# Cross-attention on one core: block 1's mask rows written by VectorE, and the last two blocks written out with a third scores buffer, x added on TensorE and the last quad of heads in two halves

**Profile.** One profiled execution on the slowest core, in us unless ns is written; L12 is line 12 of the kernel. 1 busy time (PEld: TensorE's weight loads), 2 busy tenths in 40 slices (PEclk: granted clock), 3 DMA queues, 4 the chain that ended last, 5 costly groups with the idle time before them and its releaser, 6 DMA issues.

```text
span 190.4 us, 3486 instructions
## 1 busy us (share of the span) xinstructions
PE 160.2 (84%) x1208; PEld 86.2 (45%) x1208; DVE 138.4 (73%) x300; ACT 100.7 (53%) x133; POOL 104.9 (55%) x128
## 2 busy tenths in 40 slices
PE   7697939798869999999999999999899898977300
PEld 7454515343324466445544554564455363534200
DVE  1775533875856669788978897798989965685993
ACT  3242144634544664666755875587577679473400
POOL 6002441434544371349597959664744946858990
PEclk9999996999988999999999999999999999999955
DMA  5959988746989985873596664747350051020115
GB/s 174 358 152 159 284 210 237 220 121 114 275 218 229 232 205 149 246 233 102 161 280 176 186 195 131 204 129 218 135 201 0 3 179 46 6 104 0 54 56 220
DMA packets 23083, 31.42 MB, mean 165 GB/s; under 512 B 3459, under 2 KB 18611, under 8 KB 23067
## 3 DMA queue, kind: packets, MB, share of 16 engines
q1 hardware_dynamic: 22234, 29.98, 55.4%
q10 hardware_dynamic: 832, 1.23, 2.0%
HBM read 11.28 MB, written 4.19 MB: 81 GB/s over the span
## 4 chain that ended last, share of the span: by engine, by line
PE 61%; DVE 13%; DMA 12%; ACT 4%; issue 4%; POOL 2%; SPq 1%; DVEq 1%; POOLq 0%; ACTq 0%
PE pv_ps L818 14%; PE work_ps L828 13%; PE work_ps L761 11%; PE scores_ps L809 11%; PE max_ps L782 8%; DVE neg_max L599 4%; DMA R<-neg_max_t 4%; DMA x_t<-in_x_cols 3%; DMA R<-first_max_t 3%; DMA R<-q 2%; DVE ctx_q L607 2%; ACT probs L496 2%; POOL y L366 1%; ACT not_full L450 1%; DVE var_eps_last L723 1%
## 5 line engine op out<-in xcount | busy, mean ns | idle before, releaser
L496 ACT ACTIVATE probs<-scores_ps 77x1024 f32<-77x1024 f32 x64 | 64.6, 1017 | 47.6 <-PE scores_ps L809 42.3
L599 DVE TENSOR_REDUCE neg_max<-max_ps 128x6 f16<-128x462 f32 (+1 forms) x84 | 45.6, 566 | 13.9 <-PE max_ps L782 13.8
L809 PE MATMUL scores_ps<-R,kb 126*77 126x512 f16 x128 | 39.7, 394 | 3.7 <-DMA R<-first_max_t 1.9
L782 PEld LDWEIGHTS max_ps<-kb,R 125*128 125x128 f16 x512 | 27.1, 100 | 34.3 <-DVE neg_max L599 16.9
L339 POOL TENSOR_TENSOR q<-q 128x512 f16<-128x512 f32 x14 | 16.2, 1155 | 43.6 <-ACT q L457 43.6
L818 PE MATMUL pv_ps<-probs,v_all 77*32 77x512 f32 x256 | 34.3, 608 | 4.2 <-ACT probs L496 3.5
L782 PE MATMUL max_ps<-kb,R 125*128 125x77 f16 x512 | 32.8, 202 | 3.4 <-DVE neg_max L599 2.5
L346 POOL TENSOR_TENSOR ctx_n<-ctx_q,rden 128x256 f32<-128x256 f32 x32 | 20.1, 628 | 21.9 <-DVE rden L609 21.8
L607 DVE STREAM_TRANSPOSE ctx_q<-pv_ps 128x512 f32<-128x512 f32 x32 | 22.8, 711 | 10.1 <-PE pv_ps L818 9.7
L828 PE MATMUL work_ps<-wo_t,ctx_e 128*128 128x256 f32 x112 | 26.9, 382 | 0.0
L761 PE MATMUL work_ps<-x_t,wq_t 128*128 128x512 f32 x48 | 24.6, 635 | 0.4
(11 more groups left out here) (70 smaller groups left out, 143.6 us busy)
## 6 DMA issues: line engine op xcount, KB each, us to landing
R<-mask_t SPq DMA_DIRECT2D x14, 616.0 KB
R<-q SPq DMA_DIRECT2D x48, 128.0 KB
x_t<-in_x_cols SPq DMA_DIRECT2D x8, 512.0 KB, 6.7
y<-in_x SPq DMA_DIRECT2D x8, 512.0 KB, 4.7
out<-y SPq DMA_DIRECT2D x7, 512.0 KB, 2.6
mask_i<-in_mask_cols SPq DMA_DIRECT2D x8, 154.0 KB
out<-y SPq DMA_DIRECT2D x2, 256.0 KB, 2.9
kb<-k SPq DMA_DIRECT2D x12, 38.5 KB, 3.3
```

The costliest lines, as they stand in the source:

```text
L496: nc.scalar.activation(probs[:, s, :, :], scores_ps[s % 2][0:KEYS, :, :], ACT.Exp).then_inc(exp_done, 1)
L599: nc.vector.tensor_reduce(to[:, t, lo:hi], max_ps[u % 2][:, 0:(hi - lo) * KEYS].rearrange("p (h k) -> p h k", k=KEYS), AX.X, ALU.max, nega ...
L782: last = nc.tensor.matmul(max_ps[u % 2][:, (h - lo) * KEYS:(h - lo + 1) * KEYS], R[m % R_RING][0:MAX_ROW, h, t * P:(t + 1) * P], kb[0:MAX_ ...
L809: last = nc.tensor.matmul(scores_ps[s % 2][0:KEYS, i, :], kb[:, 2 * s + i, n // PER_BATCH, :], R[n % R_RING][:, 2 * s + i, :], start=True, ...
```

**Starting point.**

| | before |
|---|---|
| median of 3 runs | 192.54 us (192.52 to 193.17) |
| profiled execution: its own time / its span | 192.26 us / 190.4 us |
| busy share PE / DVE / ACT / POOL | 84% / 73% / 53% / 55% |
| chain that ended last, by engine | PE 61%, DVE 13%, DMA 12%, ACT 4%, issue 4%, POOL 2% |
| PE busy between 62 and 152 us | 87.54 of 90.00 us |
| DVE's two copies of block 0's mask rows | 7.64 to 9.99 us (2.35 us) |

**Task.**

```python
def _L0_xattn_ref(query, key, value, mask, W_Q, W_K, W_V, W_O, gamma, beta):
    residual = query                       # x: (4, 1024, 256); key = value = ctx: (4, 77, 256)
    q = _split_heads(query, W_Q)           # 16 heads of 16
    k = _split_heads(key, W_K)
    v = _split_heads(value, W_V)
    scores = jnp.einsum('bhqd,bhkd->bhqk', q, k) / np.sqrt(D_K)
    scores = jnp.where(mask[:, None, :, :] == 1, jnp.float32(-1000000000.0), scores)
    p = jax.nn.softmax(scores, axis=-1)
    ctx = jnp.einsum('bhqk,bhkd->bhqd', p, v)
    concat = ctx.transpose(0, 2, 1, 3).reshape(B, S, D_MODEL)
    out = jnp.einsum('bsd,ed->bse', concat, W_O) + residual
    mu = jnp.mean(out, axis=-1, keepdims=True)
    var = jnp.mean((out - mu) ** 2, axis=-1, keepdims=True)
    return (out - mu) * jax.lax.rsqrt(var + LN_EPS) * gamma + beta
```

**Patch.** The mask rows of block 1 are copied into R by DVE from mask_t, as those of block 0 are, and their two DMAs are gone; copy_tail(1, 0) moves into block 0's step 1, and the loads of x for block 0, of gamma and of beta are issued later. From the last two steps of block 6 on, the scores use three buffers; the third is the pair of banks in which the maxima were computed. The steps of block 7 are written out in an order of their own on PE and DVE. In its last quad the values product and DVE's work on it go by two halves of 256 queries, and the division is done by DVE. The x of the last block is added by a product with an identity on TensorE into the bank of the output projection, the layer norm reads that bank, and the last store is issued by ACT. The statistics of the layer norm have two sets of buffers in place of one, and POOL's and ACT's work for blocks 4 to 6 is reordered, with one addition of beta on DVE.

```diff
@@ -63,8 +64,7 @@
 
 def loaded_R(m):
 
-    loads = LOADS_R * (m // R_RING + 1)
-    return 16 * (loads - LOADS_R + FIRST_LOADS_R if m % R_RING == 0 else loads)
+    return 16 * (LOADS_R * (m // R_RING + 1) - (m % R_RING < SPREAD))
 
 
 def nm_at(n):
@@ -95,6 +95,15 @@
     return units[:before], units[before:]
 
 
+
+THIRD_FROM = PAIRS * (BLOCKS - 2) + NM_AT + 2
+
+
+def scores_buffer(k):
+
+    return (k % 2, 2) if k < THIRD_FROM else ((k - THIRD_FROM + 2) % 3, 3)
+
+
 def cross_attention(nc, x, x_cols, ctx_cols, mask_cols, w_q, w_k, w_v, w_o, gamma, beta, out):
     stack = ExitStack()
     with stack:
@@ -115,6 +124,7 @@
         beta_sb = sb("beta_sb", [P, D])
 
         ident16 = sb("ident16", [P, P], F16)
+        ident32 = sb("ident32", [P, P])
         ones16 = sb("ones16", [KEYS, P], F16)
...
@@ -156,17 +166,21 @@
         warm_sb = sb("warm_sb", [P, 2])
 
         scores_ps = [ps(f"scores_ps{i}", [P, 2, BLOCK]) for i in range(2)]
-        max_ps = [ps(f"max_ps{i}", [P, BLOCK]) for i in range(2)]
+        max_all = ps("max_ps", [P, 2, BLOCK])
+        max_ps = [max_all[:, i, :] for i in range(2)]
+        scores_ps.append(max_all)
         pv_ps = ps("pv_ps", [P, BLOCK])
         work_ps = ps("work_ps", [P, BLOCK])
-        max16 = max_ps[0][:, :].bitcast(F16)
+        max16 = max_all[:, 0, :].bitcast(F16)
         pv16 = pv_ps[:, :].bitcast(F16)
 
         k_ps = [max_ps[0][:, 0:PAIR_KEYS], max_ps[1][:, 0:PAIR_KEYS],
                 work_ps[:, 0:PAIR_KEYS], work_ps[:, PAIR_KEYS:2 * PAIR_KEYS]]
         k_second = work_ps[:, 0:2 * PAIR_KEYS].rearrange("p (e c) -> p e c", e=HALVES)
         q_ps = [[scores_ps[m][:, e, :] for e in range(HALVES)] for m in (0, 1)]
-        last_ps = [max_ps[0][:, 0:D], max_ps[1][:, 0:D], scores_ps[0][:, 0, 0:D], scores_ps[0][:, 1, 0:D]]
+        last_ps = [scores_ps[0][:, 0, 0:D], scores_ps[0][:, 1, 0:D], work_ps[:, 0:D], scores_ps[1][:, 0, 0:D]]
+
+        last_pv = [pv_ps[:, 0:BLOCK // 2], scores_ps[1][:, 1, 0:BLOCK // 2]]
 
         s_wq, s_wk, s_wv, s_wo, s_ctx, s_gb = (sem(f"s_{c}") for c in ("wq", "wk", "wv", "wo", "ctx", "gb"))
...
@@ -274,30 +288,32 @@
             load_q(0, 0)
             load_q(0, 1)
             load_mask_i(2)
-            load_mask(1, 0)
-            load_mask(1, 1)
+            load_mask_i(3)
             load_xt(2)
             load_q(1, 0)
             load_k(1, 0)
             load_k(1, 1)
             load_q(1, 1)
-            load_mask_i(3)
             load_xt(3)
             for e in range(HALVES):
                 load_mask(2, e)
             for e in range(HALVES):
                 load_q(2, e)
-            for w, to in ((gamma, gamma_sb), (beta, beta_sb)):
-                sp.dma_start(to[:, :], w.rearrange("(a d) -> a d", a=1).to_broadcast([P, D])).then_inc(s_gb, 16)
 
             for n in range(N):
                 if 1 <= n and n + 2 < N:
                     load_mask(n + 2, 1)
                     load_q(n + 2, 1)
+                if n == 1:
+                    load_x(0)
                 if n + 4 < N:
                     load_mask_i(n + 4)
                     load_xt(n + 4)
-                load_x(n)
+                if n >= 1:
+                    load_x(n)
+                if n == 1:
+                    for w, to in ((gamma, gamma_sb), (beta, beta_sb)):
+                        sp.dma_start(to[:, :], w.rearrange("(a d) -> a d", a=1).to_broadcast([P, D])).then_inc(s_gb, 16)
                 if n + 3 < N:
                     load_mask(n + 3, 0)
                     load_q(n + 3, 0)
@@ -305,10 +321,6 @@
                     store_y(n - 3)
             store_y(N - 3)
             store_y(N - 2)
-            for half in range(2):
-                sp.wait_ge(last_shifted, half + 1)
-                sp.dma_start(out_rows[:, N - 1, 2 * half:2 * half + 2, :], y[(N - 1) % Y_RING][:, 2 * half:2 * half + 2, :]
-                             ).then_inc(s_y[(N - 1) % Y_RING], 16)
             for i in range(Y_RING):
                 uses = (N - 1 - i) // Y_RING + 1
...
@@ -425,17 +438,46 @@
                 norm(n, 2)
                 if n >= 2:
                     times_gamma(n - 2, 0)
+
+            norm(N - 4, 3)
+            times_gamma(N - 6, 1)
+            plus_beta(N - 6, 0)
...
+            norm(N - 3, 3)
+            times_gamma(N - 5, 1)
+            plus_beta(N - 5, 0)
+            norm(N - 2, 0)
+            plus_beta(N - 5, 1)
+            moments(N - 4)
+            norm(N - 2, 1)
+            times_gamma(N - 4, 0)
+            norm(N - 2, 2)
+            times_gamma(N - 4, 1)
+            plus_beta(N - 4, 0)
+
+            norm(N - 2, 3)
+            moments(N - 3)
+            norm(N - 1, 0)
+            plus_beta(N - 4, 1)
+            times_gamma(N - 3, 0)
+            norm(N - 1, 1)
             times_gamma(N - 3, 1)
-            norm(N - 1, 3)
+            norm(N - 1, 2)
+
             moments(N - 2)
-            for half in range(2):
-                plus_beta(N - 3, half)
             for half in range(2):
                 times_gamma(N - 2, half)
             for half in range(2):
                 two = slice(2 * half, 2 * half + 2)
                 pool.wait_ge(last_ve, half + 1)
                 nc.gpsimd.tensor_tensor(rstd_last[:, two], var_eps_last[:, two], minus_half[:, two], ALU.pow).then_inc(last_rstd, 1)
+            for half in range(2):
                 plus_beta(N - 2, half)
 
...
@@ -545,11 +589,16 @@
                             q_hi(n + 3, 1)
                     if s == nm_at(n) and n + 1 < N:
                         turn_max(n + 1)
-                    if s in (6, 7) and n >= 2:
-                        for t in (2 * (s - 6), 2 * (s - 6) + 1):
+                    at = {N - 2: 5, N - 1: 3}.get(n, 6)
+                    if s in (at, at + 1) and n >= 2:
+                        for t in (2 * (s - at), 2 * (s - at) + 1):
                             apply(n - 2, t)
             for t in range(TILES):
                 apply(N - 2, t)
+            for half in range(2):
+                act.wait_ge(last_shifted, half + 1)
+                act.dma_start(out_rows[:, N - 1, 2 * half:2 * half + 2, :], y[(N - 1) % Y_RING][:, 2 * half:2 * half + 2, :]
+                              ).then_inc(s_y[(N - 1) % Y_RING], 16)
 
 
...
+                if half == 0 and m > 1:
+                    dve.wait_ge(ve_ready, 2 * (m - 1))
                 for t in (2 * half, 2 * half + 1):
                     dve.wait_ge(bn_ready, TILES * m + t + 1)
-                    nc.vector.bn_aggr(mean_var[:, t, :], bn[:, t, :]).then_inc(mv_ready, 1)
+                    nc.vector.bn_aggr(mean_var[:, m % 2, t, :], bn[:, m % 2, t, :]).then_inc(mv_ready, 1)
...
+            def turn_last(half):
+                chunks = slice(half * CHUNKS // 2, (half + 1) * CHUNKS // 2)
+                m, t = N - 1, QUADS - 1
+                dve.wait_ge(pv_done, QUADS * m + t + half + 1)
+                dve.wait_ge(ctx_normed, QUADS * m + t)
+                nc.vector.transpose(ctx_q[:, t % 2, chunks, :], last_pv[half]).then_inc(pv_turned, 1)
+                dve.wait_ge(pv_turned, QUADS * m + t + half + 1)
+                nc.vector.reciprocal(rden[:, t % 2, chunks], ctx_q[:, t % 2, chunks, DK]).then_inc(rden_ready, 1)
+                dve.wait_ge(rden_ready, QUADS * m + t + half + 1)
+                nc.vector.tensor_tensor(ctx_n[:, 1, chunks, DK:2 * DK], ctx_q[:, t % 2, chunks, 0:DK],
+                                        rden[:, t % 2, chunks].unsqueeze(2).to_broadcast([P, CHUNKS // 2, DK]),
+                                        ALU.mult).then_inc(ctx_normed, 1)
+                dve.wait_ge(ctx_normed, QUADS * m + t + half + 1)
+                nc.vector.transpose(ctx_e[m % 2][:, 1, half * BLOCK // 2:(half + 1) * BLOCK // 2], ctx_n[:, 1, chunks, :]
+                                    ).then_inc(ctx_e_ready, 1)
 
...
+                                      mask_t[m][:, :].unsqueeze(1).to_broadcast([KEYS, PER_HALF, BLOCK])).then_inc(first_mask, 1)
 
             nc.vector.memset(warm_sb[:, 1:2], 0.0)
             eq(0)
@@ -649,16 +719,17 @@
             mask_product(0)
             k_lo(0)
             k_lo(1)
-            spread_mask(0)
-            spread_mask(1)
+            spread_mask(0, 0)
+            spread_mask(0, 1)
             q_scale(0, 0, q_ps[0][0])
             eq(1)
             q_lo(0, 0)
             q_scale(0, 1, q_ps[0][1])
             q_lo(0, 1)
             mask_product(1)
-            copy_tail(1, 0, 8)
+            spread_mask(1, 0)
             q_scale(1, 0, q_ps[1][0])
+            spread_mask(1, 1)
             k_lo_second()
             for u in range(TILES):
                 reduce_max(0, u)
@@ -668,25 +739,24 @@
             reduce_max(0, TILES + 2)
             reduce_max(0, TILES + 3)
 
-            for n in range(N):
-                last = n == N - 1
+            for n in range(N - 1):
                 for s in range(STEPS):
                     before, behind = split_units(n, s)
```

(189 more changed lines are left out.)

15 lines of the change are left out of this document (7 added, 8 removed).

**After the run.** Run time went down by 4.3%.

The changed kernel takes 184.00 us (median of 4 executions, 183.16 to 188.72) beside 192.53 us (191.66 to 193.17) before: a ratio of 0.957, 95% interval 0.949 to 0.966. On another chip it took 184.84 us beside 192.39 us: 0.966, interval 0.957 to 0.974. The first profiled execution of the changed kernel took 188.72 us, with TensorE at half clock for a while in the start-up; the profile shown here is another, from the second chip, of 184.37 us.

What follows compares the result with a forecast made beforehand. PE, busy for 87.54 of 90 us between 62 and 152 us, was left alone; gains lay at the start-up, last two blocks and tail: 2.5 + 1.5 + 4.5 = 8.5 us, so 192.5 - 8.5 = 184.0 us, range 180.5 to 188.0.

Steps and rivals of the forecast that it cites:

- Start-up: Start of the kernel: two transfers of maxima wait behind R's loads, each lands 1 to 2 us sooner; 2.5 us saved.
- the sum: Whole kernel: 2.5 us at the start, 1.5 us in the last two blocks, 4.5 us at the end; 8.5 us saved.
- Last two blocks: Blocks 6 and 7: a third buffer lets PE run on and reordered engine lists feed it; 1.5 us saved.
- the 2.4 us: From 158 to 172 us: PE busy for 11.6 of 14 us, the rest waits between scores and exponentials.
- Tail: End of the kernel: POOL's division and DVE's four additions of x leave the chain, halves overlap the projection; 4.5 us saved.
- The shorter list on DVE: End of the kernel: DVE's list from the last values product falls from 15 us to some 10.5.
- the forecast reason that POOL's work for block 6 comes earlier: End of the kernel: subtract-and-multiply steps, 1.54 us for two beside a busy POOL, should shrink as that work moves forward.
- The idea that the halves let the projection begin early: End of the kernel: the projection can begin under the second half's work; no size of its own.
- the reciprocal roots behind two gamma products on POOL: End of the kernel: the last roots stand behind these products and may hold the end back; no size of its own.
- The strongest way to a slower kernel: DVE's block 1 copies delay the first maxima by 2.35 us, values turns wait for POOL: 194 us; slower given 0.03.
- The other half of it: End of the kernel: DVE's written-out order makes turns of the values wait for POOL's gamma products, eating the tail's gain.

Runs made afterwards that it cites:

- the start-up part alone: Block 1's mask copies on DVE and the later loads of x for block 0, gamma and beta, added to the kernel before: 188.16 us, ratio 0.982.

**Why the prediction was right, and where it missed.**

The forecast was 184.0 us and 184.00 us was measured, but that close an agreement is luck: one term was 1.7 us too small and another 2.3 us too large, and the profiles compared below differ by 7.8 us, not by the 8.5 us of the medians. The outcome has two causes of about equal size, the start-up with 4.2 us (3.0 us of them TensorE's clock) and the tail with 4.4 us. The last two blocks lost 0.8 us. The marks used are ACT's copies of a block's turned maxima.

**Start-up: 2.5 us forecast from transfers that land sooner; 4.2 us measured, 1.2 us of them from the transfers and 3.0 us from the clock.** The forecast was that small transfers of maxima waited behind the bulk loads of R and would land 1 to 2 us sooner each. With the start-up part alone the kernel took 188.16 us beside 192.39 us, so the gain is this part's. The first transfer did land sooner: it took 5.78 us in the chain before and has left it, with the first scores at 26.20 us in place of 28.02 us, 1.8 us. The second did not land sooner after its issue, but 0.6 us later (6.69 and 7.31 us), though the DMA share beside it fell (0.97 from 47 to 54 us before, 0.80 from 44 to 51 us now). It only starts earlier. So the transfers bring 1.2 us, half of the forecast, and a wait behind R's loads is not shown for the second.

What the sum put at nothing is TensorE's clock. In the kernel before, TensorE was busy for 0.93 of the 4 us up to 28 us, and the granted clock of the next 4 us was 0.57; a second idle time, up to 54 us, was followed by 0.69. The levels are 2.4 and 1.2 GHz, and these are mixtures of them. Behind the first wait, the stretch from the first scores to the last copy of block 0's maxima took 6.36 us (28.02 to 34.38 us) and takes 4.83 us (26.20 to 31.03 us). Behind the second, the stretch from the landing of block 1's maxima to the turned maxima of block 2 took 12.93 us and takes 11.43 us. That is 1.5 us each, and it is the clock's: with products of zeros put into these waits of the kernel before, and no transfer shorter, both stretches went to full clock and took 4.88 and 11.43 us. That run reached the turned maxima of block 2 only 2.0 us earlier (66.91 to 64.93 us), as its two transfers took 0.4 and 0.6 us longer.

That the clock is where the traces differ shows in the changed kernel itself. Two of its executions had spans of 186.9 and 182.6 us; 4.3 us of the difference lie ahead of the turned maxima of block 2, where the slower one has windows of 4 us at 0.70, 0.50 and 0.76 of full clock and the other none. From the landing of block 1's maxima to the turned maxima of block 2 every profile at full clock takes 11.43 us; the kernel before took 12.93 us, the slower execution 14.57 us. The change makes the half clock rarer and does not rule it out. All 19 executions of the kernel before that were timed beside it had a mean granted clock of 0.968 or less, while the same tail with a full clock in the start-up gave 0.975 in the profiled execution; of nine listed executions of the changed kernel six had 0.992 or more. The Trainium skill, "TensorE: Matmul & The Clock Gate", Part 1, says that the throttled state is the default and activity releases it, and that the same kernel varies from run to run; the trace agrees, with 0.57 behind an idle wait and 1.00 once that wait was filled, and with the two spans of one kernel above.

On the queues: the 6 KB of maxima were issued by ACT and took 5.78 us while R's loads, issued by SP, kept the DMA share at 0.98 (20 to 24 us). The Trainium skill, "DMA: Bandwidth & Descriptors", section "Issuing engines are not separate DMA queues", says that transfers from either run on the same 16 engines; the trace agrees. In the changed kernel the share between 24 and 28 us is 0.36 instead of 0.86, and this transfer has landed by 26.20 us.

**Last two blocks: wrong, 1.5 us of gain forecast and 0.8 us of loss measured.** The step that failed was to count the 2.4 us in which TensorE idled between 158 and 172 us as waits that a third buffer of scores and a reordered list on each engine would remove. In the trace of the kernel before, the two idle times that make up the 2.4 us stand ahead of values products and end with an exponential:

```profile
161.25 1.07 PE L818 MATMUL pv_ps<-probs,v_all 77*32 77x512 f32 x8 [0.68 <-ACT probs L496]
...
172.04 1.07 PE L818 MATMUL pv_ps<-probs,v_all 77*32 77x512 f32 x8 [1.74 <-ACT probs L496]
```

The larger one is the wait for the very last exponential, behind which no scores are left to write, and TensorE never idled ahead of a product of scores there. With two buffers in place of three, all else changed, the stretch from the turned maxima of block 6 to the last exponential was 0.56 us longer: that is what the third buffer gives. The reordering of block 6 cost more. It moves an output projection, residuals and statistics forward in block 6, ahead of scores and maxima that were on the path. At the first of these spots a reduction of maxima on DVE stands behind the statistics and TensorE waits 0.85 us for it; the projection then stands ahead of the next scores, and ACT waits 2.06 and 1.36 us for scores. The maxima of block 7 are turned 17.38 us after those of block 6, and were 15.33 us. With block 6 put back in its former order that interval was 15.33 us again, and the stretch 34.81 us, 1.1 us shorter than in the changed kernel and 0.3 us shorter than before. So the loss is block 6's order, shown; which of the pieces moved in it cost how much, and how block 7's new order divides into gains and losses, was not tried.

**Tail: 4.5 us forecast and 4.4 us measured** (18.42 to 14.02 us from the last exponential to the end, and 14.01 us with only the last blocks and the tail changed). The shorter list on DVE is the gain, as forecast. From the last exponential to DVE's last instruction it was 15.05 us and is 9.92 us, where some 10.5 us were forecast; from there to the end it was 3.37 us and is 4.10 us, so 0.7 of 5.1 us are given back. From the first of the last statistics (before: the first addition of x) to DVE's last instruction it was 10.53 us and is 5.76 us. The four additions of x, 1.4 us of it, are gone. The four subtract-and-multiply steps took 2.68 us and take 1.84 us, but not for the forecast reason that POOL's work for block 6 comes earlier: POOL is in its gamma products (172.73 to 175.23 us) while the first two take 0.44 us each. They now read and write PSUM, which may be why; that was not tried apart. The four last steps took 2.67 us and take 1.80 us. A larger item was in no forecast, the two additions of epsilon to 128x2 variances, 2.1 us before and 0.3 us now. Before, then in the changed kernel:

```profile
178.19 1.20 DVE L723 TENSOR_SCALAR var_eps_last<-mean_var_last 128x2 f32<-128x2 f32 x1
...
180.96 0.88 DVE L723 TENSOR_SCALAR var_eps_last<-mean_var_last 128x2 f32<-128x2 f32 x1
```

```profile
173.92 0.17 DVE L801 TENSOR_SCALAR var_eps_last<-mean_var_last 128x2 f32<-128x2 f32 x1
...
175.99 0.17 DVE L801 TENSOR_SCALAR var_eps_last<-mean_var_last 128x2 f32<-128x2 f32 x1
```

The two before ended at 179.39 and 181.84 us, within 0.03 us of the end of POOL's additions of beta (179.37 us) and gamma products (181.81 us). Whether DVE was held by them was not tried.

The idea that the halves let the projection begin early brought little: from the last exponential to that first instruction it was 4.52 us and is 4.16 us, though the hop to POOL is gone as well. For the part given back at the very end the forecast named the reciprocal roots behind two gamma products on POOL. They do stand there, but DVE did not wait for them; what ends late is POOL's own list, of which the roots are one item. The chain that ended last in the changed kernel:

```profile
172.73 2.50 POOL y L379 x2
175.23 0.65 POOL rstd_last L479
...
176.93 2.45 POOL y L385 x2
```

It is block 6 that ends the kernel: its gamma products, then block 7's roots, then its additions of beta, done at 179.38 us, 0.88 us after DVE has finished block 7, and then its 512 KB store. How much earlier the kernel would end without that list was not tried.

The strongest way to a slower kernel, that DVE's copies delay the first maxima by 2.35 us, did not come about: the first reduction started at 18.26 us, and at 18.20 us before. The other half of it, turns of the values that wait on DVE for gamma products on POOL, did not either: from about 150 us on every wait of DVE in the trace ends with TensorE, 6.8 us in seven waits.

**What to carry to other kernels.**

Where TensorE idles for some microseconds in a start-up, read the granted clock of the stretch behind the wait as well as the wait: here a wait cost its own length and then 1.5 to 3 us more at half clock. Filling it took back the half clock, shortening it both. When work is moved forward to relieve a tail, look at what it is put ahead of: the tail's gain was the same 4.4 us with and without the move in block 6, which cost 1.1 us. And split a forecast at marks that repeat in every trace; a total that agrees to 0.1 us can hold two terms that are off by some 2 us each, and a term that looks right can hold two that cancel.

**What the runs showed beyond expectation.**

With 78 products of zeros put into TensorE's waits in the kernel before, the turned maxima of block 2 came 2.0 us earlier, though both transfers that it waits for took longer. Outside the start-up the executions repeat closely whatever happened ahead: from the turned maxima of block 2 to those of block 6 it took 69.96 us in the kernel before, 69.97 us in both profiled executions of the changed one, and at most 70.13 us in any profile. Nearly all the spread of the times (190.08 to 195.83 us over 19 executions of the kernel before) must then come from the start-up; that is an inference from the eight profiles, not a measurement of each execution.
